# An attention and expert kernel: the last two batches routed by pairs of tiles, and the router's constants made after the first tiles' maxima

### What does this kernel compute?

```python
x = x + xattn(layernorm(x), ctx, mask)          # (4, 512, 128), keys and values from ctx (4, 77, 128)
z = layernorm(x)
probs = softmax(z @ router_w + router_b)        # nine choices, the last one is the token itself
top_v, top_i = top_k(probs, 2)
gates = sum(one_hot(top_i, E + 1) * top_v[..., None], axis=-2)
h = gelu(einsum("btd,edf->ebtf", z, w1))        # eight experts, F = 512
y = einsum("ebtf,efd->ebtd", h, w2)
out = x + einsum("bte,ebtd->btd", gates[..., :E], y) + gates[..., E:] * z
```

### What does the change do?

The first two batches are routed as before; batches 2 and 3 are routed as four pairs of tiles, each with its own second normalisation, choice, placing and sends. A pair's steps are counted from its last tile: normalised two steps later, chosen and placed two more steps on. The last pair but one and the last (tiles 12 and 13, 14 and 15) are done behind the attention. GpSimd adds the part of the ninth choice of batch 1 after the first pair's sends. The statistics of batch 3 move from ahead of the first maximum to the third step of batch 0; the router's constants and the refined statistics of batch 3 move to the end of its fourth step. With the constants goes the signal by which SyncE starts to load the experts' weights.

```diff
+        ROUTED = [range(TT * b, TT * b + TT) for b in range(B - 2)]
+        ROUTED += [range(2 * h, 2 * h + 2) for h in range((B - 2) * TT // 2, NT // 2)]
+        NR = len(ROUTED)
+        TAIL = NR - 2
+
+        def routing(i, later):
+
+            return [r for r in range(TAIL) if ROUTED[r][-1] + 2 + later == i]
+
+        def batch_of(r):
+
+            return ROUTED[r][0] // TT
+
+        def part(r):
+
+            return range(ROUTED[r][0] % TT, ROUTED[r][-1] % TT + 1)
+
...
-            def prepare(m):
-
-                pool.wait_ge(row_ready, m + 1)
-                pool.tensor_copy(rows2[m][:, :, 0:D], rows1[m][:, :, 0:D]).then_inc(rowb_ready, 1)
+            def prepare(r):
+
+                b, ts = batch_of(r), slots_of(r)[0]
+                pool.wait_ge(row_ready, r + 1)
+                pool.tensor_copy(rows2[b][:, ts, 0:D], rows1[b][:, ts, 0:D]).then_inc(rowb_ready, 1)
...
-            send(B - 1)
-            send(B)
+                if n < B - 2:
+                    identity(n - 1)
+            for r in range(B - 2, NR):
+                if r < TAIL:
+                    prepare(r)
+                send(r)
+                if r == B - 2:
+                    identity(B - 3)
             identity(B - 2)
             identity(B - 1)
 
...
-            act.wait_ge(stats1_ready, B)
-            seeds(seed1[:, TT:NT], mv1[:, TT:NT, 1], 2, seed1_ready)
+            act.wait_ge(stats1_ready, B - 1)
+            seeds(seed1[:, TT:NT - TT], mv1[:, TT:NT - TT, 1], 2, seed1_ready)
...
+                for r in routing(i, 0):
+                    seeds2(r)
+                for r in routing(i, 1):
+                    norm2(r)
+                    x2n_t(r)
...
+                if t == 3 and kind == "first":
+                    act.wait_ge(stats1_ready, B)
+                    seeds(seed1[:, NT - TT:NT], mv1[:, NT - TT:NT, 1], 3, seed1_ready)
...
+            seeds2(TAIL)
             attn_t(NT - 2, 0)
-            ex_t("tail", B, 0, 1)
-            seeds2(B - 1)
-            norm2(B - 1)
+            ex_t(NT - 1)
+            norm2(TAIL)
+            norm2_again(TAIL)
+            x2n_t(TAIL)
             attn_t(NT - 1, 1)
-            x2n_t(B - 1)
-            norm2_again(B - 1)
-            logits_out(B - 1)
-            seeds2(B)
-            router_exp(B - 1)
-            ranks_out(B - 1)
-            norm2(B)
-            x2n_t(B)
-            norm2_again(B)
-            logits_out(B)
-            router_exp(B)
-            ranks_out(B)
+            logits_out(TAIL)
+            seeds2(NR - 1)
+            router_exp(TAIL)
+            ranks_out(TAIL)
+            norm2(NR - 1)
+            x2n_t(NR - 1)
+            norm2_again(NR - 1)
+            logits_out(NR - 1)
+            router_exp(NR - 1)
+            ranks_out(NR - 1)
...
-            for b in range(1, B):
+            for b in range(1, B - 1):
                 stats1(b)
 
-            dve.wait_ge(consts, 14)
-            dve.wait_ge(ld_small, 16 * 4)
-            dve.tensor_copy(iota9[:, :], iota9i[:, :])
-            dve.memset(zero8[:, :], 0.0)
-            dve.tensor_copy(thr[:, :], thr_i[:, :])
-            dve.tensor_copy(jot[:, :], jot_i[:, :])
-            dve.tensor_scalar(padrows[:, D + 1:D + 2].bitcast(I32), dest[:, 0:1], 0, NTOK * TOPK, ALU.mult,
-                              ALU.add).then_inc(pads_ready, 1)
-            link(dve.tensor_copy(ebase[:, :], ebasei[:, :]))
-
-            link(dve.tensor_scalar(ebase[:, E:E1], ebase[:, E:E1], float(P), None, ALU.add))
-            link(dve.tensor_copy(nextrow[:, :], ebase[:, :]))
+            def router_constants():
+
+                dve.wait_ge(consts, 14)
+                dve.wait_ge(ld_small, 16 * 4)
+                dve.tensor_copy(iota9[:, :], iota9i[:, :])
+                dve.memset(zero8[:, :], 0.0)
+                dve.tensor_copy(thr[:, :], thr_i[:, :])
+                dve.tensor_copy(jot[:, :], jot_i[:, :])
+                dve.tensor_scalar(padrows[:, D + 1:D + 2].bitcast(I32), dest[:, 0:1], 0, NTOK * TOPK, ALU.mult,
+                                  ALU.add).then_inc(pads_ready, 1)
+                link(dve.tensor_copy(ebase[:, :], ebasei[:, :]))
+
+                link(dve.tensor_scalar(ebase[:, E:E1], ebase[:, E:E1], float(P), None, ALU.add))
+                link(dve.tensor_copy(nextrow[:, :], ebase[:, :]))
...
                 i = n * TT + t
                 less_max(kind, n, t)
                 if t == 0 and kind == "first":
-                    refine1(slice(TT, NT), 2)
+                    refine1(slice(TT, NT - TT), 2)
                     spread_v()
                 if t == 2 and kind == "first":
+                    stats1(B - 1)
+                if t == 2 and kind == "first":
                     dve.wait_ge(xb_ready, B)
-                if t == 3 and kind != "first":
-                    choose(n - 1)
-                if kind != "first" or t >= 2:
+                if not routing(i, 0):
+                    for r in routing(i, 2):
+                        choose(r)
+                if i >= 2:
                     i_ = residual(i - 2, (t + 2) % 4)
-                    if t == 1:
-                        i_.then_inc(stats_ready, 1)
-                if kind != "first" or t >= 1:
+                for r in routing(i, 0) + ([TAIL] if i - 2 == ROUTED[TAIL][-1] else []):
+                    i_.then_inc(stats_ready, 1)
+                if routing(i, 0):
+                    for r in routing(i, 2):
+                        choose(r)
+                if i >= 1:
                     weigh(i - 1, (t + 1) % 2)
-                if t == 1 and kind != "first":
-                    refine2(n - 1)
-                if t == 3 and kind != "first":
-                    place(n - 1)
+                for r in routing(i, 0):
+                    refine2(r)
+                if t == 3 and kind == "first":
+                    router_constants()
+                    refine1(slice(NT - TT, NT), 3)
+                for r in routing(i, 2):
+                    place(r)
 
             batches(dve, step)
-            residual(NT - 2, 2).then_inc(stats_ready, 1)
-            refine2(B - 1)
+            refine2(TAIL)
+            residual(NT - 2, 2)
             weigh(NT - 1, 1)
             residual(NT - 1, 3).then_inc(stats_ready, 1)
-            choose(B - 1)
-            refine2(B)
-            place(B - 1)
-            choose(B)
-            place(B)
+            choose(TAIL)
+            refine2(NR - 1)
+            place(TAIL)
+            choose(NR - 1)
+            place(NR - 1)
```

More of the change, by code:

```diff
@@ L218, in build @@
         sent = [sem(f"sent{t}") for t in range(TT)]
+        sent_last = [sem(f"sent_last{t}") for t in range(TT)]
         tab_ready, lg_c, zeroed = sem("tab_ready"), sem("lg_c"), sem("zeroed")
@@ L235, in build @@
         block = es.enter_context(nc.Block())
[L239 to L246, removed]
@@ L247, in build @@
-        PRE_XN, PRE_Q, PRE_V = B, B + 1, B + 2
[L248 to L260, removed]
@@ L264, in part @@
[L264 to L283, removed]
@@ new lines, in x2n_fills, with add_fills, add_x2n @@
+        def x2n_fills(r):
+            tiles = list(part(r))
+            return [(h, tiles[2 * h:2 * h + 2]) for h in range(-(-len(tiles) // 2))]
+        PRE_XN, PRE_Q, PRE_V = B, B + 1, B + 2
+        FILLS = {}
+        def add_fills(*names):
+            for name in names:
+                FILLS[name] = B + 3 + len(FILLS)
+        def add_x2n(r):
+            add_fills(*[("x2n", r, h) for h, _ in x2n_fills(r)])
+        for i in range(NT):
+            n, t = divmod(i, TT)
+            add_fills(*[("lg", r) for r in routing(i, 2)])
+            if i >= 1:
+                add_fills(*[("T", i - 1, p) for p in range(len(PIECES))])
+            if t == 3 and n < B - 1:
+                add_fills(("q", n + 1))
+            add_fills(*[("rk", r) for r in routing(i, 2)])
+            if t == 1 and n < B - 1:
+                add_fills(("xn", n + 1))
+            for r in routing(i, 1):
+                add_x2n(r)
@@ L289, in slots_of, with fill @@
+        add_fills(*[("T", NT - 1, p) for p in range(len(PIECES))])
+        for r in range(TAIL, NR):
+            add_x2n(r)
+            add_fills(("lg", r), ("rk", r))
+        def fill(*name):
+            return FILLS[name], FILLS[name] % 2
         def slots_of(r):
-            _, tiles = part(r)
-            return slice(tiles[0], tiles[-1] + 1), TT if r == B else 0
+            tiles = part(r)
+            return slice(tiles[0], tiles[-1] + 1), (TT + 1) * (r % 2)
         def stand_alone(eng):
@@ L350, in _ @@
             for t in range(TT):
-                sp.wait_ge(sent[t], 32 * B)
+                sp.wait_ge(sent[t], 32 * (B - 1))
+                sp.wait_ge(sent_last[t], 32)
             def load(j, u, first):
@@ L470, in send @@
                 pool.wait_ge(slot_ready, r + 1)
-                for t in tiles:
-                    for c, rows in enumerate((rows1[k], rows2[k])):
+                for t in part(r):
```

(190 more changed lines are left out.)

19 lines of the change are left out of this document (7 added, 12 removed).

### What does the profiler show before the change?

How to read it: one execution, slowest core, us unless ns; L and a number is a source line. 1 busy time by engine, 2 the same in 40 slices (tenths; PEclk the granted TensorE clock), 3 DMA queues, 4 the chain that set the end, 5 groups by cost and what they waited for, 6 DMA issues and landing times.

```text
span 235.1 us, 5330 instructions
## 1 busy us (share of the span) xinstructions
PE 197.0 (84%) x1515; PEld 166.0 (71%) x1518; DVE 151.9 (65%) x496; ACT 101.0 (43%) x209; POOL 101.4 (43%) x147
## 2 busy tenths in 40 slices
PE   7894799999998999999744939999999999999200
PEld 2452488878876887778732319999999999999200
DVE  3699949798889788998856603545555455554135
ACT  2511456677866786578563102333333333333000
POOL 8269101000207840782177782454545444444400
PEclk9999569999999999999985785999999999999855
DMA  3607995000001100110011412122222222220088
GB/s 102 179 0 316 285 336 149 1 3 0 3 1 41 42 0 3 38 39 3 1 53 44 141 42 54 52 72 67 64 66 62 68 62 68 57 58 5 3 273 263
DMA packets 20133, 18.31 MB, mean 78 GB/s; under 512 B 3207, under 2 KB 16576, under 8 KB 20111
## 3 DMA queue, kind: packets, MB, share of 16 engines
q1 hardware_dynamic: 16687, 13.91, 20.3%
q0 software_dynamic: 2272, 3.75, 5.0%
q10 hardware_dynamic: 1152, 0.37, 0.6%
HBM read 10.54 MB, written 8.43 MB: 81 GB/s over the span
## 4 chain that ended last, share of the span: by engine, by line
PE 58%; DVE 21%; ACT 7%; DMA 5%; issue 4%; POOL 2%; SPq 1%; POOLq 0%; DVEq 0%; ACTq 0%
PE ps_s L938 15%; PE ps_av L812 11%; PE ps_av L947 8%; PE ps_o L947 7%; PE ps_t L803 5%; DVE sc L1075 4%; DVE mx L1071 4%; DMA pair_sb<-pairs 3%; ACT ex L658 3%; PE ps_s L779 2%; PE ps_s L715 2%; PE ps_t L929 2%; ACT xn_sb L564 2%; POOL slots L473 2%; PE ps_o L791 1%
## 5 line engine op out<-in xcount | busy, mean ns | idle before, releaser
L520 POOL DMA_INDIRECT pairs<-yg,xg x39 | 38.2, 980 | 40.6 <-DVE yg L1219 39.5
L694 ACT ACTIVATE hT<-ps_s 128x512 f32<-128x512 f32 x39 | 23.3, 597 | 58.7 <-PE ps_s L938 58.7
L473 POOL DMA_INDIRECT slots<-rows,slot x32 | 31.6, 987 | 32.8 <-DVE slot L1137 24.6
L938 PE MATMUL ps_s<-xgT,w_now 128*128 128x128 f32 x312 | 43.2, 283 | 0.0
L812 PE MATMUL ps_av<-vbd,exT 128*128 128x99 f32 x320 | 40.3, 280 | 0.0
L812 PEld LDWEIGHTS ps_av<-vbd,exT 128*128 128x128 f32 x320 | 39.2, 199 | 1.4 <-issue 1.4
L938 PEld LDWEIGHTS ps_s<-xgT,w_now 128*128 128x128 f32 x312 | 39.6, 199 | 0.1
L1212 DVE COPY w_now<-w_sb 128x512 f32 x39 | 17.4, 447 | 19.5 <-issue 15.8
L1071 DVE TENSOR_REDUCE mx<-ps_s 128x8 f32<-128x616 f32 x32 | 25.4, 793 | 2.9 <-PE ps_s L779 2.5
L1075 DVE TENSOR_TENSOR sc<-ps_s,mx 128x616 f32<-128x616 f32 x32 | 25.6, 800 | 1.1
L658 ACT ACTIVATE ex<-sc 128x1232 f32<-128x1232 f32 x16 | 19.7, 1229 | 14.4 <-DVE sc L1075 14.2
(11 more groups left out here) (162 smaller groups left out, 242.5 us busy)
## 6 DMA issues: line engine op xcount, KB each, us to landing
xg<-slots SPq DMA_DIRECT2D x39, 65.0 KB, 1.8
pairs<-zeros SPq DMA_DIRECT2D x4, 512.0 KB, 4.4
w_sb<-in_L_ffn_w SPq DMA_DIRECT2D x1, 2048.0 KB, 11.2
pair_sb<-pairs SPq DMA_DIRECT2D x3, 512.0 KB, 5.0
x_sb<-in_x SPq DMA_DIRECT2D x4, 256.0 KB, 6.3
out<-out_sb SPq DMA_DIRECT2D x3, 256.0 KB, 3.0
pairs<-yg,xg POOLq DMA_INDIRECT x39, 2.2
slots<-rows,slot POOLq DMA_INDIRECT x32, 2.3
```

The lines of the kernel that those rows point to most:

```text
L473: pool.indirect_dma_start(slots, bass.IndirectOffsetOnAxis(ap=slot[k][:, t, c:c + 1], axis=0), rows[:, t, :], None, bounds_check=ROWS - 1, ...
L520: pool.indirect_dma_start(pairs, bass.IndirectOffsetOnAxis(ap=xg[:, u, D + 1:D + 2].bitcast(U32), axis=0), yg[:, u % 4, :], None, bounds_c ...
L694: act.activation(hT[:, u % 2, :], ps_h[u % 2], ACT.Gelu).then_inc(h_used, 1)
L938: m = pe.matmul(ps_h[par][:, P * c:P * (c + 1)], w1_now[:, par, P * c:P * (c + 1)], xgT[:, par, :], start=True, stop=True)
```

### How fast was the old version?

| What | Value |
|---|---|
| time, median of 3 (lowest to highest) | 236.57 us (234.52 to 237.36) |
| the profiled execution: time, span | 236.83 us, 235.1 us |
| mean granted TensorE clock | 0.912 |
| busy share of PE, PEld, DVE, ACT, POOL | 84%, 71%, 65%, 43%, 43% |
| 0 to 23.2 us: busy PE, DVE, POOL; granted clock | 17.5, 16.4, 15.4 us; 1.00 |
| 23.2 to 45 us: busy PE, DVE, POOL; granted clock | 19.8, 17.0, 1.6 us; 0.77 |
| 90 to 110 us: busy PE, DVE, POOL; granted clock | 19.1, 17.6, 11.3 us; 1.00 |
| 120 to 130 us: busy PE, DVE, POOL; granted clock | 4.5, 7.2, 7.7 us; 0.61 |
| 130 to 141.6 us: busy PE, DVE, POOL; granted clock | 7.2, 3.3, 9.6 us; 0.79 |

### What happened to the run time?

The edit cost 0.69% of the run time.

The changed kernel is slightly slower: ratio 1.0069 to the kernel before, 95% interval 1.004 to 1.0099; medians of 20 runs 239.36 us (236.05 to 242.21) and 236.19 us (234.52 to 237.47). The ratio leaves out eight executions of the changed kernel that lay over 1.5% above its fastest, and the profile shown here is a second one of the same kernel (238.57 us, span 236.8 us), without the additional fall of the clock that the first one had.

A forecast was written before the change was run, and what follows sets the result against it. The prediction took VectorE to bound the kernel at the start. Its terms, -6.3 - 1 + 1.5 + 2 - 1.5 = -5.3 us, gave 231.3 us, expected between 228 and 235.5 us.

The forecast's parts named there:

- The first maximum comes about 6.3 us earlier: At the start: VectorE, without batch 3's statistics and the constants ahead, takes it at about 16.9 us, 6.3 us off the path.
- TensorE waits less, which gains 1 us of clock: First products at the start: 3.86 us at reduced clock against 2.37 us later; 1 us of that 1.5 us counted as gained.
- The moved work costs 1.5 us in batch 0: Batch 0: constants about 1.2 us, statistics and second refinement about 2.2 us; VectorE's slack leaves about 1.5 us paid.
- The extra pass costs 2 us: Routing by pairs: one more pass of about 3 us on VectorE, 17.6 us busy of 20, charged at 2 us.
- Behind the attention 1.5 us are gained: GpSimd's sends behind the attention: about four left instead of six at the last slots, less a slightly longer chain: 1.5 us off.
- The strongest way to the other side: VectorE paces the steps, added work paid in full, last pair's chain eats the sends' gain: near 236.7 us; no separate chance.

### Why was the prediction wrong?

The prediction was 231.3 us, faster by 5.3 us; the kernel came out 0.7% slower. Main cause: two gains were counted that the kernel gives back on VectorE. Routing batch 2 as two pairs puts one more pass into steps that VectorE already paced, and from the maximum of tile 11 (the moment at which VectorE begins to take the maxima off that tile's scores) to the last residual the kernel takes 39.6 us instead of 35.2 us, 4.5 us more before rounding. With the start as before, batch 2 routed whole and batch 3 still by pairs, that stretch took 35.2 us and the kernel, its GpSimd additions kept out of the sends, took 0.9937 of the time before. And of the earlier start little is left: the moved start alone measured 0.9948 of the time before (1.2 us; 1.6 us by the medians), where the prediction's three terms for it made 5.8 us (6.3 + 1 - 1.5).

- *The first maximum comes about 6.3 us earlier.* Nearly right: 17.5 us instead of 23.2 us, 5.7 us.
- *TensorE waits less, which gains 1 us of clock.* Wrong, and the step that failed lies just ahead of it: nothing was charged for what the refinement meets at its new time. The prediction took GpSimd's additions to hold up only copies such as those of the constants. The refinement, five short VectorE operations that finish the statistics of batches 1 and 2 for ScalarE's normalisation, was moved into the same 5 us and held up in the constants' place: 3.7 us instead of 1.0 us. ScalarE's normalisation waited for it, TensorE waited 3.3 us for ScalarE, and the first products took 3.77 us at the reduced clock, as before (3.86 us). With the additions begun only behind the refinement, the refinement took 1.0 us, the products 2.37 us, and the kernel 231.71 us, against 234.59 us for the moved start without that wait. So without that collision the start gives 4.5 us of the 5.8 us.
- *The moved work costs 1.5 us in batch 0.* Mis-sized: tile 2 to tile 4, by their maxima, takes 12.8 us instead of 10.2 us, so 2.6 us. The constants themselves are even shorter than the 1.2 us predicted, 0.9 us, but statistics and refinement add their full time, and the slack of VectorE that was seen in this stretch is mostly a wait early in it, ahead of the moved work.
- *The extra pass costs 2 us.* Mis-sized, and decisive: 4.5 us. By the maxima of the steps it is 1.6 us in the step of tile 11 (0.9 us the first pair's refinement, and 0.8 us in which TensorE waits for the choice of batch 1, now made behind the residual), 2.4 us in that of tile 13 (1.3 us its choice, 1.2 us its placing), 1.0 us back in that of tile 14, and 1.6 us behind the maximum of tile 15. There TensorE waits twice, 1.06 and 0.97 us (0.25 and 0.94 us before), and runs its next transposes at a lower clock (1.70 us for seven, 0.93 us before). Of the first wait 0.6 us is one copy that grew from 0.15 to 0.74 us beside GpSimd's additions for batch 1; no run took this part away alone. The prediction had the pass right in itself: refinement, choice and placing of the first pair take 3.3 us where it said about 3 us. With VectorE at 17.6 us in 20 us in hand, it charged two thirds of that, and nothing for TensorE's waits for the later choices and for the clock behind them.
- *Behind the attention 1.5 us are gained.* Nearly right: from the last slots to the start of the last send 5.0 us instead of 6.6 us, but the last pair's own chain, from the last residual to its slots, is 9.5 us instead of 9.0 us, so 1.1 us are left.
- The sum as measured to the last send, by the two profiles: -0.9 us at the maximum of tile 11, +4.5 us, +0.5 us, -1.6 us, so +2.5 us, which is 138.1 - 135.6. The profiled executions as wholes differ by 1.7 us.

The strongest way to the other side that the prediction named was VectorE pacing the steps, so that everything put into them is paid in full. That is what happened in batches 2 and 3. Its 236.7 us had no price for the collision with GpSimd (from the first maximum to that of tile 2 it is 14.4 us instead of 12.2 us), and 3 us for a pass that cost 4.5 us.

On the collision the Trainium skill, SBUF — State Buffer, section "Who interferes with whom", says that a VectorE operation with two inputs from SBUF contends with a GpSimd operation that reads SBUF, that one in a two-port mode, which `tensor_scalar` can enter, contends with any, and that the lock is exclusive. By that the refinement had to collide with the additions as soon as it was moved beside them, and the trace agrees: 0.77, 1.19 and 1.18 us for three operations that take 0.17 us alone.

### What carries over to other kernels?

Work that is taken from ahead of a critical operation moves all that follows it to an earlier time too: look at what the other engines do at the new time of each operation, not only at the one that comes first. Where an engine is busy for nine tenths of a stretch and the chain passes through it, count on paying work put into its steps in full (here 4.5 us for a pass of 3.3 us), and so a split into more passes has to win more behind the stretch than a whole pass costs within it. An experiment that reorders one engine's queue needs a look at what now stands between the items that matter.

### What did the runs show of the hardware?

VectorE operations of eight elements for each partition lost up to 1.0 us each to GpSimd's additions, one after the other, not once for the group: three operations in a row, 0.77, 1.19 and 1.18 us, of which the latter two took about one addition (1.23 us) each. A copy of four elements for each partition, late in the attention, took 0.74 us beside an addition and 0.15 us without. The large operations on the maxima, whose big input lies in PSUM, ran beside the first of these additions at their usual 0.79 and 0.80 us (at 19.04 and 19.86 us of the changed kernel). The same section of the Trainium skill's page says that an operation with at most one input from SBUF, outside of the two-port modes, doesn't contend with GpSimd, and these operations agree.

The granted clock fell behind TensorE's wait. With the moved start alone, where TensorE waited 2.70 us for ScalarE ahead of the first products, it was 0.82 of full speed from 22 to 28 us and 0.61 from 28 to 34 us (a mix of both levels, 1.2 and 2.4 GHz). In the profile of the changed kernel, with a wait of 3.32 us, it was 0.95 and 0.76. With the moved start and the additions later, where the wait was 0.92 us, it stayed at 1.00, so 2.4 GHz. Two lines each of the view by windows, first the start alone, then with the additions later:

```profile
22.00:28.00 6.00, 3.30 (x23) 2.64 (x24) 5.83 (x11) 2.97 (x7) 2.71 (x10) 0.82 0.48 185
28.00:34.00 6.00, 6.00 (x36) 5.25 (x36) 1.91 (x4) 2.21 (x4) 0.00 (x0) 0.61 0.00 0
```

```profile
22.00:28.00 6.00, 5.08 (x47) 4.26 (x46) 4.87 (x9) 4.39 (x10) 5.47 (x12) 1.00 0.50 200
28.00:34.00 6.00, 5.00 (x46) 4.32 (x45) 5.76 (x19) 3.22 (x7) 0.70 (x1) 1.00 0.00 0
```
